# An earlier x load for the second batch, and the last output projections in banks of their own

## The edit

The x of the second batch (`load_x` of batch 0's step) is issued by the sync engine in the opening list, after the row loads of the first half and before the stores of the second half; it was issued in batch 0's first step, behind all of them. The second half's staging in the opening takes ct slices 7 and 6 in place of 0 and 1. In the last batch, the first-half outputs of tiles 2 and 3 stand after the values of pair 6 and of pair 7, ahead of their `high` and `low` steps; the four second-half outputs use banks 0 to 3, with no wait for a free bank.

```diff
@@ steps_of_batch
-        at_start[0] = [("load", 1)]
+        at_start[0] = [] if first else [("load", 1)]
...
-        for pair in (PAIRS - 2, PAIRS - 1):
-            order += [("values", 0, pair), ("high", 0, pair), ("low", 0, pair)]
-        order += [("out", 0, i, 0) for i in (2, 3)] + [("out", 0, i, 1) for i in range(TB)]
+        for pair, i in ((PAIRS - 2, 2), (PAIRS - 1, 3)):
+            order += [("values", 0, pair), ("out", 0, i, 0), ("high", 0, pair), ("low", 0, pair)]
+        order += [("out", 0, i, 1) for i in range(TB)]
@@ before_batches
-            *[("turn_x", 1, k) for k in range(KC)], *[("qk", 1, w, t) for t in range(2) for w in range(2)],
+            *[("turn_x", 1, k) for k in range(KC)], *[("qk", 1, w, 0) for w in range(2)], ("load", 2), *[("qk", 1, w, 1) for w in range(2)],
@@ staging
-            return [ct[:, w, :] for ct in self.ct]
+            return [ct[:, PAIRS - 1 - w, :] for ct in self.ct]
@@ home
+        if isinstance(b, int) and b == B - 1 and n >= self.used[-1] - TB:
+            return self.c.bank[n - (self.used[-1] - TB)]
@@ wait_bank_free
+        if isinstance(b, int) and b == B - 1 and n >= self.used[-1] - TB:
+            return
@@ sync
-                    self.load_x(sp, b)
+                    self.load_x(sp, b + a[0] - 1)
```

More of the change, by code:

```diff
@@ L1106, in walk @@
             for n, (kind, *a) in numbered(order):
-                s, bank = sets[n % 2], self.home(b, n)
+                s, bank = sets[n % 2], self.home(b, n) if kind in USES_BANK else None
                 if kind in ("turn_x", "qk", "v"):
@@ L1177, in walk @@
             for n, (kind, *a) in numbered(order):
-                s, free, bank = sets[n % 2], self.set_free[n % 2], self.home(b, n)
+                s, free, bank = sets[n % 2], self.set_free[n % 2], self.home(b, n) if kind in USES_BANK else None
                 if kind in ("max", "skip"):
@@ L1279, in walk @@
             for n, (kind, *a) in numbered(order):
-                s, bank = sets[n % 2], self.home(b, n)
-                if isinstance(b, int) and b < 0 and n in (KC, self.ALONE):
+                s, bank = sets[n % 2], self.home(b, n) if kind in USES_BANK else None
+                if isinstance(b, int) and b < 0 and kind in USES_BANK and n in (KC, self.ALONE):
                     pe.wait_ge(self.w_lo, {KC: 2, self.ALONE: W_CHUNKS}[n])
```

## The computation

```python
x = x + 0.5 * ffn(layernorm(x))      # mixture of 8 experts, top 2
x = x + attention(layernorm(x))      # the part that changes
x = x + 0.5 * ffn(layernorm(x))

def attention(x):                    # B, T, D_MODEL = 8, 512, 256; HEADS, D_K, D_V = 16, 16, 64
    q, k, v = heads(x @ Wq), heads(x @ Wk), heads(x @ Wv)
    attn = softmax(causal(q @ k.T / sqrt(D_K)))
    return merge(attn @ v) @ Wo
```

## The kernel as it stood

| what | value |
|---|---|
| median of 3 runs | 1486.85 us |
| profiled execution, device time | 1485.1 us |
| its span | 1483.3 us |
| TensorE matmul busy (PE) | 1256.0 us, 85% |
| VectorE busy (DVE) | 917.3 us, 62% |
| ScalarE busy (ACT) | 723.7 us, 49% |
| GpSimd busy (POOL) | 751.8 us, 51% |
| mean granted TensorE clock | 0.944 of full speed |
| granted clock, 415 to 435 us | 0.61 |
| granted clock, 1080 to 1100 us | 0.91 |

### Its profile

The page is one execution under the profiler, slowest core; times in us unless marked ns, Lnnn a source line. Parts: engine busy times, 40 slices in busy tenths (PEclk is TensorE's granted clock), DMA queues, the critical chain, the costliest instruction groups (busy, mean ns, idle before and its releaser), DMA issues.

```text
span 1483.3 us, 30180 instructions
## 1 busy us (share of the span) xinstructions
PE 1256.0 (85%) x8674; PEld 1039.3 (70%) x8675; DVE 917.3 (62%) x2305; ACT 723.7 (49%) x1864; POOL 751.8 (51%) x614
## 2 busy tenths in 40 slices
PE   2719999999468999999999999999855539999997
PEld 2718888888355767777776777777644528888886
DVE  6483444444348787878777777777747664444443
ACT  3433333433246766666666666666613333333332
POOL 7715677776124343434344444434418416777775
PEclk9999999999779999999999999999995559999999
DMA  8543444444463416070423417060016444444444
GB/s 288 180 128 56 72 75 76 72 75 65 137 143 87 99 44 142 2 170 12 126 58 80 104 31 153 0 157 14 1 50 192 118 131 66 72 75 75 75 72 58
DMA packets 95364, 134.71 MB, mean 91 GB/s; under 512 B 17296, under 2 KB 61072, under 8 KB 95312
## 3 DMA queue, kind: packets, MB, share of 16 engines
q1 hardware_dynamic: 62912, 78.95, 20.6%
q0 software_dynamic: 27264, 37.82, 15.8%
q10 hardware_dynamic: 5136, 17.30, 3.8%
HBM read 72.16 MB, written 61.88 MB: 90 GB/s over the span
## 4 chain that ended last, share of the span: by engine, by line
PE 63%; DVE 16%; issue 6%; ACT 6%; DMA 4%; POOL 2%; SPq 1%; POOLq 0%; ACTq 0%; DVEq 0%; PEldq 0%
PE psum L73 14%; PE psum L75 12%; PE psum L74 12%; PE psum L1323 6%; DVE negmax L1218 5%; ACT p_rows L1127 5%; PE psum L677 4%; PE psum L1335 4%; PE psum L604 3%; PE psum L1262 3%; PE psum L671 2%; PE psum L597 2%; DVE p_rows L1151 2%; PE psum L1270 1%; DVE xf L577 1%
## 5 line engine op out<-in xcount | busy, mean ns | idle before, releaser
L1151 POOL TENSOR_SCALAR p_rows<-p_rows,factor 128x128 f32<-128x128 f32 (+3 forms) x256 | 273.4, 1085 | 413.8 <-DVE factor L1227 413.8
L1127 ACT ACTIVATE p_rows<-psum,negmax 128x512 f32<-128x512 f32 (+3 forms) x512 | 263.2, 533 | 127.2 <-DVE negmax L1218 127.2
L1218 DVE TENSOR_REDUCE negmax<-psum 128x1 f32<-128x512 f32 (+3 forms) x512 | 209.2, 479 | 50.8 <-PE psum L1270 50.8
L701 ACT ACTIVATE h<-psum 128x512 f32<-128x512 f32 x142 | 84.8, 597 | 318.4 <-PE psum L75 318.4
L727 DVE TENSOR_TENSOR xt_lo<-psum,xt_hi 128x256 fp32r<-128x256 f32 x142 | 60.3, 424 | 253.9 <-ACT xt_hi L705 252.0
L415 POOL DMA_INDIRECT xg<-moe_xf,ids x142 | 140.2, 987 | 124.4 <-DVE ids L583 68.8
L1323 PE MATMUL psum<-ident,p_rows 128*128 128x128 f32 x1280 | 167.4, 279 | 26.7 <-ACT p_rows L1127 23.7
L1323 PEld LDWEIGHTS psum<-ident,p_rows 128*128 128x128 f32 x1280 | 148.2, 143 | 44.0 <-ACT p_rows L1127 23.6
L73 PE MATMUL psum<-w_hi,ht_lo 128*128 x568 | 170.6, 300 | 0.2
L74 PE MATMUL psum<-w_lo,ht_hi 128*128 x568 | 158.7, 279 | 0.0
L75 PE MATMUL psum<-w_hi,ht_hi 128*128 x568 | 158.6, 279 | 0.0
(11 more groups left out here) (168 smaller groups left out, 2810.6 us busy)
## 6 DMA issues: line engine op xcount, KB each, us to landing
staged<-in_w ACTq DMA_DIRECT2D x32, 512.0 KB, 3.8
q_rows<-q_rows_d SPq DMA_DIRECT2D x64, 192.0 KB, 5.0
k_rows<-k_rows_d SPq DMA_DIRECT2D x64, 192.0 KB, 5.6
q_rows_d<-xn_or_qk SPq DMA_DIRECT2D x45, 256.0 KB
moe_xf<-xf SPq DMA_DIRECT2D x16, 512.0 KB, 4.4
k_rows_d<-qk_hi SPq DMA_DIRECT2D x30, 256.0 KB
x_rows<-in_x SPq DMA_DIRECT2D x4, 1024.0 KB, 14.0
x_after_first<-x_rows SPq DMA_DIRECT2D x4, 1024.0 KB, 8.8
```

Of the source, the lines that this page charges most:

```text
L1127: last = act.activation(m.rows_of(h)[:, IN_ROWS[i]:IN_ROWS[i] + (i + 1) * P], s[:, AT_QUERY[i]:AT_QUERY[i] + (i + 1) * P], ACT.Exp, bias=m ...
L1151: last = eng.tensor_scalar(m.rows_of(h)[:, cut], m.rows_of(h)[:, cut], m.factor[h % 2][:, i:i + 1], None, ALU.mult)
L1218: dve.tensor_reduce(m.negmax[:, i, h % GH:h % GH + 1], s[:, AT_QUERY[i]:AT_QUERY[i] + (i + 1) * P], AX.X, ALU.max, negate=True).then_inc(s ...
```

## Expected

The prediction took both ends of the attention to be bound by a chain of short waits, not one full engine. Gains of 1.1 us (opening) and 3.5 us (end) summed to 4.6 us, giving 1482.3 us, range 1478 to 1486.5.

## Measured

The kernel now needs 0.53% less time.

The changed kernel takes 1480.14 us (median of 8 runs, 1475.76 to 1481.83); the kernel before, measured beside it, 1487.45 us (8 runs). The ratio is 0.9947, 95% interval 0.9929 to 0.9965: 7.9 us less by the ratio, with 5.2 to 10.6 us in the interval. The profiled execution took 1479.56 us.

What follows compares the result with a forecast made beforehand.

Steps and rivals of the forecast that it cites:

- The chances: Prediction's odds for the whole kernel: faster by over 0.5% 0.17, within 0.5% 0.79, slower 0.04.
- The opening: Attention's start: VectorE's 2.63 us wait for x goes, but the scores cap the gain at some 1.1 us.
- The end: Attention's last outputs: four in banks of their own plus the new order, last add at 1102.2, 3.5 us less.
- The price that the forecast set for the new order: Attention's end: a first-half output's add of 0.42 us stands ahead of the subtraction that the last values wait for.
- the next stage starts on that add, so it moves with it: Behind the attention's last add: the next stage shifts with the end's 3.5 us; no further gain was added.
- The way to be slower that the prediction named: Opening: 512 KB of x delay rows and stores some 3 us, reduced clock costs 5 us or more: about 1491 us.
- 4.6 us: Whole kernel: the forecast's summed gain, 1.1 us at the opening plus 3.5 us at the end, 0.3%.

## Afterwards

### Why the prediction was right, and what its sum left out

The prediction (1482.3 us, 1478 to 1486.5) held with 1480.14 us measured, and the main cause is the one that it named: the last four output projections no longer hand one bank (one of eight areas for TensorE's sums) to and fro between TensorE, which writes it, and VectorE, which adds it to x. With the banks alone changed, the stretch from the last-but-one values to the last add fell from 20.34 us to 17.26 us, 3.08 us; with the new order as well it is 16.93 us. The chances fit less well: 0.79 went to a change within 0.5%, and the measured 0.53% lies just beyond it, with an interval of 0.35 to 0.71% that holds both.

- **The opening: 1.1 us forecast, 0.98 us measured.** The forecast kept 1.1 us of VectorE's wait of 2.63 us for the second batch's x, since the scores would come next. The wait went, but the maxima behind it need scores that TensorE only starts at about 439 us. A wait of 1.54 us for them took its place. With the earlier load alone the same stretch was 0.97 us shorter.
- **The end: 3.5 us forecast, 3.41 us measured.** The forecast added up the last values, one output ahead of their subtraction, and four outputs without a hand-over; counted from the values before them, each of these steps came within 0.2 us of it. Four outputs came 1.42 us apart instead of 2.19 us. The price that the forecast set for the new order was there too: the last values start 0.48 us later (0.42 us forecast), since an add now precedes the subtraction that they wait for. The order alone still gains about 1.1 us, because one of the two first-half outputs fills idle time of TensorE; together with the banks it adds 0.33 us, as both shorten the same row of outputs.
- **The step that failed: "the next stage starts on that add, so it moves with it".** It moved by more. The next stage's first weights were in use 4.48 us after their issue instead of 5.61 us, and the exponential of its gate, which chooses the experts, came 1.07 us sooner relative to that issue. The changed kernel has four instructions fewer on TensorE, the waits for a free bank. Seven kernels were traced, once each. In all five with at least one of those waits an instruction fetch (one packet that brings TensorE the next block of its program) ran within 5 us of the last add, and the weights landed after 5.40 to 5.99 us. In the two without any there was none, and they landed after 4.38 and 4.48 us. Putting back four waits that hold up nothing brought back the fetch and a landing of 5.99 us.
- **The way to be slower that the prediction named.** It held that 512 KB more in the opening delay the rows and keep TensorE's clock low. The second half's row loads were issued 2.2 us later (428.97 us against 426.75 us), but no score waited for them, and the second and third pairs' scores stayed 10.8 us apart; the granted clock of 416 to 436 us was 0.59 against 0.63.

With the landing the sum is 1.0 + 3.4 + 1.1 = 5.5 us, inside the timed 5.2 to 10.6 us; 4.6 us was just outside. Timed alone, the earlier load gave 1.6 us (interval 0 to 3.1 us) and the end 5.2 us (3.1 to 7.4 us), which fits 1.0 and 4.5 us. Whether the 2.4 us between 5.5 us and the middle of the interval is more than chance stays open.

### What to carry to other kernels

Where several small products share one accumulation bank, read the distance from one to the next against the matmuls alone: 2.19 us against 1.42 us was the whole price here, and a bank for each gave it back. A wait that disappears is worth only the time to the next thing its engine needs: look up when that is ready before the whole wait is booked. And when two traces differ by a microsecond where nothing was changed, look at the instruction queue among the transfers, since removing instructions moves the fetches.

### What the runs showed that I had not expected

**A data transfer lands later beside an instruction fetch.** The Trainium skill, "Runtime: NRT & Kernel Launch", section "Instruction fetch mechanics", says that each sequencer fetches its program through a DMA queue of its own in blocks of 16 KiB, and that crossing a block boundary is "mostly hidden". The traces agree that there is a queue and a block (one packet of 0.02 MB), and differ on hidden at this point: the first weights are in use 0.9 to 1.5 us later, between the fastest kernel with a fetch (5.40 us against 4.48 us) and the slowest (5.99 us). Why four instructions decide it can be read from TensorE's next row in the changed kernel:

```profile
1120.68 1.97 PE L597 MATMUL psum<-ident,xf 128*128 128x128 f32 x8 [19.18 <-DVE xf L472]
```

TensorE stands still for 19.18 us just behind the start of the stage, and the fetch that fell ahead of this wait before falls into 1120 to 1140 us after. Counted in TensorE's matmuls and weight loads, it started behind 15,737 to 15,740 of them in the five kernels with a fetch here, ahead of the wait, and behind 15,747 and 15,752 in the two without, past the wait; with three of the four waits removed it still fell ahead. Before, the packet took 5.5% of 16 engines during 1109 to 1110 us, which is 0.88 us of one engine. In the other four kernels with a fetch it took 0.88, 0.88, 1.71 and 2.45 us, and the delay does not follow these lengths (landings of 5.98, 5.40, 5.55 and 5.99 us). That the fetch delays loads that are spread over several engines is argued from the coincidence and from the four waits; the runs do not show it step by step.

**The batches between opening and end differ from run to run by 4 us with the same code.** From the seventh pair's scores to the last-but-one values, the seven traces show 604.7 to 608.8 us. The two longest (607.5 us with the order of the end alone, 608.8 us with the whole end and the old load) are those with a mean granted clock of 0.94 in 960 to 1070 us, part of it at 1.2 GHz, where the others have 1.00 (2.4 GHz throughout); it fell between 1040 and 1050 us, in 10 us in which TensorE was busy for 7.5 and 7.9 us, after 30 us with 9.6 us or more busy in each 10, and no edit touches that stretch. The other five were busy for 7.5 to 8.2 us in the same 10 us and kept 1.00, so these shares do not explain the fall; nor is the clock all of it, since one of the five took 606.8 us. One execution of this kernel can't tell a microsecond; the times of single stretches can.
